# A two-layer graph network: where ScalarE makes the scaled copy of the edge product, and gathers without an index limit

**Profiler page.** One profiled execution on the slowest core, in us unless ns is written; L12 is line 12 of the kernel. 1 busy time (PEld: TensorE's weight loads), 2 busy tenths in 40 slices (PEclk: granted clock), 3 DMA queues, 4 the chain that ended last, 5 costly groups with the idle time before them and its releaser, 6 DMA issues. The chain is left out here.

```text
span 1461.2 us, 25667 instructions
## 1 busy us (share of the span) xinstructions
PE 1110.9 (76%) x5216; PEld 682.7 (47%) x5216; DVE 1102.0 (75%) x2965; ACT 896.8 (61%) x1816; POOL 984.0 (67%) x992
## 2 busy tenths in 40 slices
PE   1299888888988888889879348898888746666660
PEld 0155444554554454545445235666556534444440
DVE  3578787887886877887788438888899978777771
ACT  0268767777776767777677425555555547676661
POOL 2756777777777777777776466665666217777775
PEclk9999989999999989999999769999999979999996
DMA  2447556566566566556565468888999579999992
GB/s 69 124 122 222 188 178 214 181 187 214 184 199 209 184 191 210 188 196 213 186 197 169 153 222 293 292 289 288 293 294 302 187 259 340 331 349 343 345 329 71
DMA packets 185034, 329.02 MB, mean 225 GB/s; under 512 B 34300, under 2 KB 38591, under 8 KB 184985
## 3 DMA queue, kind: packets, MB, share of 16 engines
q1 hardware_dynamic: 109107, 194.14, 40.2%
q10 hardware_dynamic: 44518, 77.85, 14.6%
q0 software_dynamic: 31360, 56.51, 14.0%
HBM read 194.09 MB, written 142.05 MB: 230 GB/s over the span
## 5 line engine op out<-in xcount | busy, mean ns | idle before, releaser
L303 POOL DMA_INDIRECT xg<-in_x,get_idx x392 | 395.4, 1009 | 156.6 <-issue 111.3
L1104 POOL DMA_INDIRECT xg<-h_d,get_idx x196 | 195.2, 996 | 115.8 <-issue 72.2
L1315 POOL DMA_INDIRECT out_x<-hn,put_idx x196 | 193.5, 987 | 110.2 <-DVE put_idx L1398 51.7
L687 POOL DMA_INDIRECT h_d<-he,put_idx x196 | 197.9, 1009 | 84.1 <-issue 52.4
L288 DVE BATCH_NORM_STATS2 st<-xg 128x6 f32<-128x256 f32 x196 | 69.7, 419 | 125.9 <-DMA xg<-in_x,get_idx 125.9
L932 ACT ACTIVATE hn<-xn,nb,rs 128x128 f32<-128x128 f32 x392 | 160.4, 483 | 1.1 <-DVE nb L842 1.1
L900 ACT ACTIVATE h1n<-x1n,rs 128x128 f32<-128x128 f32 x392 | 155.6, 481 | 1.7 <-DVE rs L771 1.7
L1227 ACT ACTIVATE hn<-bank,biasc_slope 128x512 f32<-128x512 f32 x98 | 67.4, 688 | 133.1 <-PE bank L1272 133.1
L994 PE MATMUL bank<-u,zn 128*128 128x128 f32 x784 | 123.5, 305 | 0.0
L994 PEld LDWEIGHTS bank<-u,zn 128*128 128x128 f32 x784 | 103.8, 206 | 23.9 <-issue 23.9
L1026 PE MATMUL bank<-tn,u1a 128*128 128x512 f32 x196 | 110.4, 647 | 0.9 <-ACT zn L944 0.9
(11 more groups left out here) (197 smaller groups left out, 2737.9 us busy)
## 6 DMA issues: line engine op xcount, KB each, us to landing
xn<-in_x SPq DMA_DIRECT2D x98, 256.0 KB, 3.0
x_d<-x1n SPq DMA_DIRECT2D x98, 256.0 KB
h_d<-h1n ACTq DMA_DIRECT2D x98, 256.0 KB, 2.1
h1n<-h_d SPq DMA_DIRECT2D x98, 256.0 KB, 4.2
xg<-x_d SPq DMA_DIRECT2D x98, 256.0 KB
keepb<-pen_d SPq DMA_DIRECT2D x49, 256.0 KB, 5.3
xe_d<-xe SPq DMA_DIRECT2D x49, 256.0 KB, 4.1
he_d<-he ACTq DMA_DIRECT2D x49, 256.0 KB, 2.4
```

Source lines behind the costliest of these rows:

```text
L303: g.indirect_dma_start(out=xg[k][:, j * D:(j + 1) * D], out_offset=None, in_=x[:, :], in_offset=bass.IndirectOffsetOnAxis(ap=get_idx[k][:, ...
L687: g.indirect_dma_start(out=h_d[:, :], in_=he[k][:, j * D:(j + 1) * D], out_offset=bass.IndirectOffsetOnAxis(ap=put_idx[k][:, j:j + 1], axi ...
L1104: g.indirect_dma_start(out=xg[k][:, j * D:(j + 1) * D], out_offset=None, in_=h_d[:, :], in_offset=bass.IndirectOffsetOnAxis(ap=get_idx[k][ ...
L1315: g.indirect_dma_start(out=out[:, :], in_=hn[k][:, j * D:(j + 1) * D], out_offset=bass.IndirectOffsetOnAxis(ap=put_idx[k][:, j:j + 1], axi ...
```

**Timings so far.**

- median of 3 runs: 1465.4 us
- the profiled execution, whole: 1462.79 us
- its span, first to last instruction: 1461.2 us
- stage A / B / O, about: 820 / 325 / 291 us
- busy PE / DVE / ACT / POOL: 76% / 75% / 61% / 67%
- mean granted TensorE clock: 0.938 of 2.4 GHz

**Reference program.**

```python
h = relu(layernorm(x))
msg = relu(concat(h[src], h[dst], w) @ W1 + b1) @ W2 + b2
agg = segment_max(msg, dst)                       # zero where a node has no edge
x = x + relu(concat(h, agg) @ U1 + c1) @ U2 + c2
h = relu(layernorm(x))
agg = segment_sum(((h @ W)[src]) * norm, dst) + bias     # self loops included
a = where(agg >= 0, agg, 0.01 * agg)
x = x + (a - mean(a)) * rsqrt(var(a) + eps) * gamma + beta
```

**Modification.** Two edits. In stage B, ACT's `edge_bias` moves from the place ahead of the relus, where it served tile i-2, to the place between the relus and the scaled node copies, where it serves tile i-1. The gathers of both stages lose `bounds_check` and `oob_is_err`; since a target index of 50000 may no longer occur there, DVE writes the target indices of stage A with a minimum against N - 1 instead of a plain copy. The scatters keep their limit.

```diff
         def place_indices(i, k):
 
             nc.vector.tensor_copy(get_idx[k][:, 0:J], src_t[:, cols(i, J)]).then_inc(a_gi, 1)
-            nc.vector.tensor_copy(get_idx[k][:, J:2 * J], dst_t[:, cols(i, J)]).then_inc(a_gi, 1)
+            nc.vector.tensor_scalar(get_idx[k][:, J:2 * J], dst_t[:, cols(i, J)], N - 1, None, ALU.min).then_inc(a_gi, 1)
...
                 g.indirect_dma_start(
                     out=xg[k][:, j * D:(j + 1) * D], out_offset=None, in_=x[:, :],
-                    in_offset=bass.IndirectOffsetOnAxis(ap=get_idx[k][:, j:j + 1], axis=0),
-                    bounds_check=N - 1, oob_is_err=False).then_inc(a_get[k], 16)
+                    in_offset=bass.IndirectOffsetOnAxis(ap=get_idx[k][:, j:j + 1], axis=0)).then_inc(a_get[k], 16)
...
                         g.indirect_dma_start(
                             out=xg[k][:, j * D:(j + 1) * D], out_offset=None, in_=h_d[:, :],
-                            in_offset=bass.IndirectOffsetOnAxis(ap=get_idx[k][:, j:j + 1], axis=0),
-                            bounds_check=N - 1, oob_is_err=False).then_inc(b_get[k], 16)
+                            in_offset=bass.IndirectOffsetOnAxis(ap=get_idx[k][:, j:j + 1], axis=0))\
+                          .then_inc(b_get[k], 16)
...
                     if there(i):
                         source_rows(i, k, h)
-                    if there(back(2, i, k, h)[0]):
-                        edge_bias(*back(2, i, k, h))
                     if there(back(1, i, k, h)[0]):
                         for d in range(2):
                             wait(act, b_ntr, 2 * (i - 1) + d + 1)
                             wait(act, b_nw, 2 * (i - 1) + d - 1)
                             s.activation(tn[d][:, :], BD[d][:, :], ACT.Relu).then_inc(b_nrelu, 1)
+                        edge_bias(*back(1, i, k, h))
                         for d in range(2):
```

**Estimate beforehand.** POOL's indirect DMAs were taken to bound stage A, a three-engine loop stage B. Removing a 30.1 us wait, minus 4 for transfers, gave 26 us, with nothing from the gathers: 1439 us, range 1409 to 1450.

**Outcome.** Faster: a run takes 3.3% less time than it did.

The changed kernel takes 1416.9 us in the median of 4 runs (1414.4 to 1419.8), against 1465.4 before: the ratio is 0.967, with a 95% interval of 0.964 to 0.969, 48.5 us less. The profiled execution took 1414.4 us, its span 1412.8 us (before 1461.2).

The account below looks back on a forecast made before the run.

Parts of the forecast that it names:

- the first rival: Gathers, stage A: the limit costs engine time, perhaps per index; at 50 ns 17 us more gain, 1422 us; chance 0.29.
- the sum itself: Whole kernel: 26 us less from stage B and nothing from the gathers, giving 1439 us.
- The mechanism of the moved copy: Stage B: ACT has `ms` ready a step before DVE needs it, so DVE's wait of 30.1 us goes.
- The prediction's own sign of being wrong: Gathers: stated to stay at 0.997 us; a difference of over 10 ns would show the prediction wrong.
- The bounds of the stages: POOL's indirect DMAs set stage A; a loop over three engines, lengthening every second step, sets stage B.
- The new wait fits: Stage B: ACT's wait for DVE's degree product fits a 3.21 us gap with 0.6 us to spare, costing nothing.
- The term for the transfers: Stage B: nearly full DMA engines hold a step at 5.70 us instead of 5.61, taking back 4 us.
- PE at 5.61 us: Stage B: PE takes 5.61 us from one edge product to the next without a gap, as long as DVE's work.
- I take zero: Gathers: removing the limit changes their time by zero, plus or minus 50 ns, as scatters and gathers last equally long.
- The MOVE: POOL's sequencer: a 29 ns instruction per DMA for the limit, claimed to cost nothing as the sequencer runs ahead.

Follow-up runs that it names:

- e8_more_loads: The changed kernel with 160 KB more loaded per step of stage B into a spare tile; 1412.0 us, 5.60 us per step.
- e12_less_both: The changed kernel with one DVE statistics pass of stage B on 8 columns and PE's subtraction of edge rows left out; 1386.6 us.
- e10_less_dve: The changed kernel with one of DVE's three statistics passes of stage B on 8 columns instead of 512; 1405.1 us.
- e3_limit_in_b: The changed kernel with the limit put back on the gathers of stage B alone; 1414.8 us, ratio 0.964.
- e5_halves: The changed kernel with two more 64-row gathers per step of stage B, one without and one with a limit; 1500.6 us.

**Why the prediction was right and where it failed.**

The forecast was 1439 us (1434 to 1446) and 1416.9 came. It lies in the stated range (1409 to 1450) only because the lower end had been drawn to take in the first rival, whose price of 50 ns per gather gives 1422; the sum itself doesn't reach it. The mechanism of the moved copy was forecast; the gain in stage A is that of the rival, which had been given a chance of 0.29. The prediction's own sign of being wrong, gathers that differ by over 10 ns, did appear.

- **The bounds of the stages** were right. POOL sets stage A, before and after; the wait for `ms` set the long steps of stage B, and it went.
- **The new wait fits** was right to a tenth of a microsecond: the copy ends at 4.59 us behind the scan (4.6 forecast), the node copy starts at 5.24 (5.21), 0.65 us to spare (0.6). Its length was 1.1 us per step, not 0.7: the absolute value ends earlier than in the step that I took it from.
- **The term for the transfers failed** ("I take 5.70 us"). It was 5.59 us. I scaled 297 GB/s by a DMA share of 0.92 and took the 323 GB/s as a ceiling, though the last stage's 349 stood beside it. In stage B 355 to 373 GB/s pass (`e8_more_loads`, `e12_less_both`). At shares of 0.98 and 1.01 the rates were a tenth apart, so a share near one doesn't say how much more would pass. The 4 us were not lost, and 2.3 us came on top of the 30.1 us of the wait: 32.4 us instead of 26. Some 2 us of that are, by an estimate from the rows, an idle time that the wait's row doesn't count. Without a wait the edge activation starts 0.08 us before the scan ends (949.93 in the kernel before, where the scan of 948.74 lasts 1.27 us), and this overlap was lost at each of the 25 waits. The rest is DVE's own step, 5.59 us rather than 5.61. By the Trainium skill (DMA: Bandwidth & Descriptors, section Bandwidth, 425 GB/s for a core alone) the sum would have been 30 us, which is nearer; no run here shows more than 373.
- **PE at 5.61 us was misread.** The edge product of 955.68 stood directly behind the scan that ended at 955.63; its wait of 0.3 us was hidden behind the ends of the transposes, which the profile models. PE's own step is 5.24 us (`e10_less_dve`). This changed nothing in the sum, as DVE has 5.59.
- **"I take zero" for the limit is the step that failed in size.** The cost of the limit was put at nothing; it is 53 ns per gather, 18 us over the steady steps of stage A, 16 to the end of the stage. The argument was that scatter and gather, which differ in what they do with an index, last equally long. That compares two DMAs that both have a limit; it can't show what having one costs. The scatters' 998 and the gathers' 997 ns were equal by chance: without a limit they are 984 and 944. Even with it their shortest are 977 and 991 ns. Nor was the spread of 977 to 1050 ns all of it: the earlier trace rows have scatters of 1.09 and 1.10 us. The first rival, at 50 ns, named this mechanism, but had it as a comparison for each index; it is fixed per DMA. The Trainium skill (Perfetto Trace Analysis, section DMA Instruction — SWDGE (GPSIMD)) has the profiled span end with the last descriptor's writing. The 53 ns do lie inside that span, 997 against 944.
- **The MOVE** on POOL's sequencer was rightly taken at nothing: it is gone from the changed kernel, and the 0.30 us between DMAs stayed.
- With both terms as measured the sum is 1465.4 - 32.4 - 16.1 = 1416.9. This is no test of its own, since both terms are parts of the same two traces, but it shows the sizes: 26 us were forecast from stage B and nothing from the gathers, and 32.4 and 16.1 came.

**What to carry to other kernels.**

Where a queue of indirect DMAs is the bound, and the indices can be made safe beforehand by an engine that idles, a gather without a limit is 53 ns shorter, 4% of its 1.30 us; where it isn't the bound it gives nothing (`e3_limit_in_b`). When an in-order engine stands between two others, look for the instruction whose input has long been there and move it to where it is wanted next, then check what stands behind its new wait: the same copy ahead of the relus would have given back 7 us. And a price that no row shows isn't zero because two rows that both contain it agree.

**What was not expected of the hardware.**

- The price of a limit on a gather is fixed per DMA: 53 ns with 128 rows, 52 ns with 64, and the same with N - 1 and 2N. A scatter pays about 15 ns.
- An indirect DMA's time on POOL hardly depends on its rows: 903 ns for 64, 947 for 128 (`e5_halves`), with 0.30 us between two that follow without a wait.
- At a DMA share of 0.97 to 0.99 the core moved 327 to 332 GB/s in stage B of the changed kernel, at 1.00 to 1.02 it moved 355 to 363 in `e8_more_loads` with the same step, and at 1.03 it moved 373 in `e12_less_both`.
